# Where the row maxima of the next head group are turned, and when two of its stack loads are issued

## The chip, the cores and the metric

The kernel runs on one core of a Trainium2 chip. The metric is device time in microseconds of a whole execution. Engines are named as in the profile: PE is TensorE (PEld its weight loads), DVE is VectorE, ACT is ScalarE, POOL is GpSimd, and SP is SyncE, which issues most DMAs. ACT issues one kind of DMA in the part treated here, the shift rows.

## The reference

A small language model tower on 8 sequences of 1024 tokens, width 256. Three stages follow each other: token features (an embedding lookup joined with interpolated spectral features), one causal attention layer with 16 heads of 16 dimensions and rotary positions, and a mixture of 8 experts with top 2 routing. The change lies in the attention, which is:

```
q = apply_rope(x @ Wq.T + bq);  k = apply_rope(x @ Wk.T + bk);  v = x @ Wv.T + bv
scores = where(causal, einsum('bqhd,bkhd->bhqk', q, k) / sqrt(D), -inf)
out    = einsum('bhqk,bkhd->bqhd', softmax(scores), v) @ Wo.T + bo
```

The softmax subtracts each query row's maximum before the exponential.

## The kernel before, in words

**Stages.** `features`, `attention` and `experts` run one after the other. Within `attention` the 8 sequences run in order, one `body` each, and every engine has its own program, written out by hand; semaphores tie them together. In the body of sequence b the rest of sequence b-1 (`post`: output projection, second normalisation, router logits) and the start of sequence b+1 (`pre`: embedding, first normalisation, q, k, v, rotary turn) are woven in as extra pieces of work. The body of sequence 0 has no `post`, that of sequence 7 no `pre`.

**Groups, steps, tiles.** The 16 heads of a sequence are 4 groups of 4. A group has 5 steps (`NSTEP`), with 4, 4, 4, 4 and 2 score tiles, 18 tiles in all, numbered 0 to 17 here. For each tile the tensor engine writes a 128 x 1024 score tile to one of two `st` banks (`score_tile`, lines 1061 and 1064), and ScalarE takes the exponential into `probs` (line 736); a tile may be written only when the exponential of the tile two before it is done. The products of the probabilities with v (`pv`, line 1082) follow a step later, in the second and third tile of a step.

**Operand stacks.** q and k stand in SBUF as stacks of split bf16 terms, `qs` and `ks`, 96 partitions for a group. The stacks of a sequence are made by POOL's rotary turns (four turns a sequence, lines 520 to 538), stored to DRAM (`parts`, line 561), and loaded group by group with six DMAs (`stacks`, line 605): q and k, each with 48, 32 and 16 partitions of 8 KB, 1.5 MB a group. The loads for group g of the next sequence wait until the scores of group g of this sequence are done, since they take its place; those for group 0 also wait for the stored parts.

**Maxima of the next group.** The row maxima can't be had from the score tile itself, so during group g the tensor engine also computes the scores of group g+1 into a ring of three PSUM banks (`max_bank`, lines 1035 and 1039), and DVE reduces each bank (`maxima`, line 850): 38 banks a group. `max_quota` spreads them over tiles 2 to 15 (`MAX_FROM`, `MAX_TILES`). The ring is shared with all other small products. When the last bank is reduced, DVE's `shift` chain (lines 857 to 864) joins the maxima and splits them into two bf16 parts, the tensor engine turns them (`max_turn`, line 1046), DVE copies the result to `mT` (line 867), and ACT issues a DMA that writes them as two further rows of `qs`, partitions 96 and 97 (`shift_rows`, line 753). These are the shift rows: with the rows of -1 in `ks` they subtract the maximum inside the score matmul, which contracts over 98 rows. So the first score tile of a group waits for the shift rows of that group (`m_rows`). `max_turned` says in which tile the turn stands: tile 17, the second of the last step.

**SP's order in a body** sets when transfers start, since SP works its list in order and waits where an item isn't ready:

```
stacks(b, 3); load_ids(b+1); load_hp(b-1); store_h(b+1); store_h2(b-1)
store_parts(b+1) x2; store_xn2(b-1); store_parts(b+1) x2
stacks(b+1, 0); stacks(b+1, 1); stacks(b+1, 2)
```

`load_ids` (line 579) brings the next sequence's token ids to `e_lhs`; DVE compares them with the partition's number in tile 3 of group 0 (`embedding_operands`, line 844), and the tensor engine's embedding products follow from tile 4 on (line 998). `store_xn2` (line 622) waits for the second normalisation of the sequence before, which DVE finishes in tile 3 of group 2 (line 839). `load_hp` brings the residual rows for the output projection.

Of the kernel before, what the change touches and what calls it, by code (L numbers as in the profile page):

```python
# [36 lines left out]
GH, NG = 4, 4  # L37
# [34 lines left out]
NSTEP = len(HEAD_TILES)  # L72
# [29 lines left out]
MAXB = max_banks()  # L102


MAX_FROM, MAX_TILES = 2, 14


def max_quota(tile_no):
# [34 lines left out]
def max_turned(s, k, pre):  # L143

    g, t = divmod(s, NSTEP)
    return g + 1 if (t, k) == (NSTEP - 1, 1) and (g + 1 < NG or pre) else None


def turns_of(s, post):
# [17 lines left out]
def body_uses(pre, post):  # L167
    r = []
    for s in range(STEPS):
        for k in range(TILES_OF_STEP[s % NSTEP]):  # L170
            g, ms = max_range(s, k, pre)
            r += [("max", g, m) for m in ms]
            if max_turned(s, k, pre) is not None:
                r.append(("mT", max_turned(s, k, pre)))
            r += extra_uses(s, k, pre, post)
        r += [("turn", g, half) for g, half in turns_of(s, post)]
    return r
# [82 lines left out]
def wait_for(eng, sem, value):  # L260

    if not isinstance(value, int) or value > 0:
        eng.wait_ge(sem, value)
# [127 lines left out]
def attention(nc, scratch, keep, x_tok, emb, pb, wq, bq, wk, bk, wv, bv, wo, bo, wr, c_interp, c_rope):  # L391
    ctx = ExitStack()
    with ctx:
# [3 lines left out]
        def sem(name):  # L397
            return ctx.enter_context(nc.semaphore(name))

        def psum(name, shape):  # L400
# [56 lines left out]
        max_joined, m_hi, m_diff, m_parts, m_rows = (  # L457
            sem("max_joined"), sem("m_hi"), sem("m_diff"), sem("m_parts"), sem("m_rows"))
# [96 lines left out]
        def store_parts(eng, b, i, c):  # L555

            rot_sem, start = turn_start(b, i, c)
            eng.wait_ge(rot_sem, start + ROT)
            eng.nop(nofuse=True)
            dst = scratch["parts"][bass.ds(b, 1), i, :, :, :, c * 512:(c + 1) * 512]  # L560
            eng.dma_start(dst.rearrange("o s (f d) h t -> (d h) (o s f) t", f=2),
                          (early_parts if b == 0 and (i, c) in FIRST_ROT else parts[:]).rearrange("p s f t -> p (s f) t")
                          ).then_inc(parts_out[i], 16)
# [3 lines left out]
        def _(sp):  # L567
# [7 lines left out]
            def load_ids(rg, b):  # L575

                wait_for(sp, ring_filled, rg.start[0])
                sp.nop(nofuse=True)
                sp.dma_start(ids, x_tok[b:b + 1, :].to_broadcast([V, T])).then_inc(ids_in, 16)
                if b:  # L580
                    sp.dma_start(e_rhs[V:V + NFRAME, DEMB:D], scratch["z"][b]).then_inc(z_in, 16)

            def store_h(rg, b):
                wait_freed(sp, rg, ("emb", 3))
                sp.nop(nofuse=True)
                sp.dma_start(rows_of("h", b), h[:]).then_inc(h_out, 16)

            def stacks(b, g):

                if g == 0:  # L590
                    for i in range(2):
                        sp.wait_ge(parts_out[i], 16 * 2 * (b + 1))
                        sp.nop(nofuse=True)

                wait_for(sp, st_done, (b - 1) * NTILES + (g + 1) * TILES_OF_GROUP)
                sp.nop(nofuse=True)

                for row, term, n in ((0, 0, 3), (3, 1, 2), (5, 2, 1)):
                    for i, buf in enumerate((qs, ks)):
                        terms = (slice(0, n), slice(term, term + 1))[i]  # L600
                        src = scratch["parts"][bass.ds(b, 1), i, terms, :, g * GH:(g + 1) * GH, :]
                        src = src.rearrange("o s d h t -> (o s) d h t")
                        if i == 1:
                            src = src.to_broadcast([n, HD, GH, T])
                        sp.dma_start(buf[row * HD:(row + n) * HD, g, :, :], src).then_inc(stack_in[g], 16)

            def load_hp(b):
                wait_for(sp, h2_out, 16 * b)
                sp.nop(nofuse=True)
                sp.wait_ge(h_out, 16 * (b + 1))  # L610
                sp.nop(nofuse=True)
                sp.dma_start(hp[:], rows_of("h", b)).then_inc(hp_in, 16)

            def store_h2(rg, b):
                wait_freed(sp, rg, ("wo", 3))
                sp.nop(nofuse=True)
                sp.dma_start(rows_of("h2", b), hp[:]).then_inc(h2_out, 16)

            def store_xn2(b):
                sp.wait_ge(normed[1], NT * (b + 1))  # L620
                sp.nop(nofuse=True)
                sp.dma_start(rows_of("xn2", b), xn[:]).then_inc(xn2_out, 16)

            def body(b, rg, pre, post):
                stacks(b, 3)
                if pre:
                    load_ids(rg, b + 1)
                if post:
                    load_hp(b - 1)
                if pre:  # L630
                    store_h(rg, b + 1)
                if post:
                    store_h2(rg, b - 1)
                if pre:
                    for i, c in TURN_ORDER[:2]:
                        store_parts(sp, b + 1, i, c)
                if post:
                    store_xn2(b - 1)
                if pre:
                    for i, c in TURN_ORDER[2:]:  # L640
                        store_parts(sp, b + 1, i, c)
                    for g in range(3):
                        stacks(b + 1, g)

            rg = Ring("pro")
# [11 lines left out]
            for g in range(3):  # L657
                stacks(0, g)
            body(0, Ring("first"), True, False)

            body(1, Ring("mid", 1), True, True)
            for b in range(2, B - 1):
                body(b, Ring("mid", b), True, True)
# [48 lines left out]
        def _(act):  # L712
# [42 lines left out]
            def body(b, rg, pre, post):  # L755
                done = 0
                for s in range(STEPS):
                    for k in range(TILES_OF_STEP[s % NSTEP]):
                        exps(b, s, k, done)
                        done += 1  # L760
                        if k == 1:
                            for g, half in copied_in(s, post):
                                copy_sums(b, g, half)
                        for use in extra_uses(s, k, pre, post):
                            if by_act(use):
                                evac(rg, use, b + 1 if use in PRE_USES.get((s, k), []) else b - 1)
                        if max_turned(s, k, pre) is not None:
                            shift_rows(rg, max_turned(s, k, pre))
# [903 lines left out]
```

## Time and profile before

| | us |
|---|---|
| median of 3 runs | 2600.55 (2597.68 to 2600.72) |
| the profiled execution | 2594.87 |
| its span, first to last instruction | 2593.0 |
| PE busy / PEld busy | 1807.6 / 1080.0 |
| DVE busy | 1283.1 |
| ACT busy | 795.6 |
| POOL busy | 704.2 |
| mean granted clock of TensorE | 0.854 of full speed |

Busy times are sums over the whole span; what a stage is worth is read from its own windows and waits. Idle time "before" an instruction is the time in which its engine did nothing ahead of it, with what ended it. SPq and ACTq rows are DMA issues, not transfers. Attention takes the span from about 70 to 1990 us, the experts the rest. All times of rows are microseconds from the start of the span.

### The profile page before, as it was taken

To read this page: it belongs to the slowest core of one execution; us is meant where nothing else is said; L and a number is where in the kernel's file an instruction comes from. 1 tells how busy PE (TensorE), PEld (TensorE's weight loads), DVE (VectorE), ACT (ScalarE), POOL (GpSimd) and SP (SyncE) were. 2 spreads that over 40 slices of the span, in tenths; PEclk is the share of its full clock that TensorE was granted. 3 is DMA by queue.
4 is the path that set the end of the run, shared out by engine and by line. 5 is a ranking of instruction groups with operands and counts; after the bars stand their busy time and mean duration, and the time that the engine had idled before them with its cause. 6 is when DMAs were issued, how large, how long until landed. Compare 5 with 4: busy or idle time off the path is not lost. (4 is left out here: it accounts for less than half of the span.)

```text
span 2593.0 us, 31874 instructions
## 1 busy us (share of the span) xinstructions
PE 1807.6 (70%) x11931; PEld 1080.0 (42%) x11932; DVE 1283.1 (49%) x2620; ACT 795.6 (31%) x946; POOL 704.2 (27%) x624
## 2 busy tenths in 40 slices
PE   7526876896786689769668876975985279999000
PEld 7302433443443344335334433542443168888000
DVE  3555544674554466545546644563763921111333
ACT  2103433443343344334334433342443111111000
POOL 0400610250061016006201700430000343320776
PEclk9957988998898899889879988997997579999555
DMA  0241132123114201321420132132011023421665
GB/s 19 72 112 43 38 86 46 46 69 77 43 42 103 58 33 66 74 62 42 97 63 33 54 86 62 42 87 69 18 34 51 0 65 94 82 84 57 182 180 156
DMA packets 113067, 176.65 MB, mean 68 GB/s; under 512 B 12756, under 2 KB 97748, under 8 KB 106598
## 3 DMA queue, kind: packets, MB, share of 16 engines
q1 hardware_dynamic: 91622, 138.63, 19.7%
q0 software_dynamic: 9984, 27.28, 4.7%
q10 hardware_dynamic: 11328, 8.92, 1.0%
q8 instruction: 89, 1.46, 0.2%
q14 instruction: 44, 0.36, 0.0%
HBM read 104.89 MB, written 69.38 MB: 67 GB/s over the span
## 5 line engine op out<-in xcount | busy, mean ns | idle before, releaser
L850 DVE TENSOR_REDUCE mx<-ring 128x1 f32<-128x512 f32 (+3 forms) x1216 | 731.4, 656 | 686.0 <-PE ring L1039 556.2
L736 ACT ACTIVATE probs<-st 128x1024 f32<-128x1024 f32 x576 | 574.5, 1023 | 789.5 <-PE st L1064 455.5
L1061 PE MATMUL st<-qs,ks 98*128 98x512 bf16 (+3 forms) x1536 | 414.3, 347 | 272.4 <-DMA qs<-mT 263.5
L1035 PE MATMUL ring<-ks,qs 96*128 96x512 bf16 (+3 forms) x1536 | 427.7, 341 | 87.5 <-DMA ks<-parts 46.6
L1061 PEld LDWEIGHTS st<-qs,ks 98*128 98x128 bf16 x1536 | 153.7, 103 | 405.8 <-DMA qs<-mT 296.7
L1082 PE MATMUL pv<-probs,vals 128*17 128x512 f32 (+3 forms) x3072 | 303.1, 514 | 0.6 <-ACT sums L748 0.6
L1035 PEld LDWEIGHTS ring<-ks,qs 96*128 96x128 bf16 x1536 | 154.0, 101 | 310.1 <-DVE mx L850 131.4
L691 POOL TENSOR_TENSOR hp<-hp,bo_sb 128x2048 f32<-128x2048 f32 x8 | 36.2, 4519 | 759.3 <-DMA hp<-h_rows 759.3
L1039 PE MATMUL ring<-b 128*128 128x128 bf16 x1024 | 205.8, 228 | 0.0
L1064 PE MATMUL st<-b 128*128 128x128 bf16 x1024 | 205.6, 232 | 0.0
L520 POOL TENSOR_TENSOR rot<-qk,rope 128x512 f32<-128x512 f32 x29 | 36.7, 1265 | 522.7 <-ACT qk L726 519.9
L1506 PE MATMUL hbk<-xT,wg_sb 128*128 128x256 f32 x640 | 146.7, 383 | 1.8 <-DVE xT L1384 1.8
L1479 PE MATMUL ybk<-wd_sb,hT 128*128 128x256 f32 x640 | 144.0, 379 | 0.0
L1082 PEld LDWEIGHTS pv<-probs,vals 128*17 128x17 f32 x3072 | 72.2, 99 | 166.6 <-issue 162.9
L1375 DVE COPY ys<-ybk 128x512 f32<-128x512 f32 x40 | 27.7, 692 | 230.1 <-PE ybk L1479 230.1
L1479 PEld LDWEIGHTS ybk<-wd_sb,hT 128*128 128x128 f32 x640 | 121.6, 190 | 16.5
L1506 PEld LDWEIGHTS hbk<-xT,wg_sb 128*128 128x128 f32 x640 | 120.1, 192 | 17.6 <-issue 2.5
L1431 ACT ACTIVATE hT<-hbk 128x512 f32<-128x512 f32 x80 | 47.8, 597 | 255.7 <-PE hbk L1506 255.7
L1064 PEld LDWEIGHTS st<-b 128*128 128x128 bf16 x1024 | 106.7, 104 | 37.0 <-issue 17.9
L1039 PEld LDWEIGHTS ring<-b 128*128 128x128 bf16 x1024 | 105.1, 103 | 6.6
L1574 POOL DMA_INDIRECT xs<-xn,xidx x80 | 76.8, 960 | 42.4 <-POOL xidx L1570 30.2
L729 ACT ACTIVATE xnT<-ring 128x512 f32<-128x512 f32 x96 | 55.4, 597 | 72.2 <-PE ring L975 71.7
(173 smaller groups left out, 2130.4 us busy)
## 6 DMA issues: line engine op xcount, KB each, us to landing
parts<-parts_sb SPq DMA_DIRECT2D x29, 768.0 KB, 3.8
qs<-parts SPq DMA_DIRECT2D x32, 384.0 KB
ks<-parts SPq DMA_DIRECT2D x32, 384.0 KB
yslot<-ys SPq DMA_DIRECT2D x40, 256.0 KB, 2.1
h_rows<-h SPq DMA_DIRECT2D x8, 1024.0 KB, 4.4
qs<-parts SPq DMA_DIRECT2D x32, 256.0 KB
ks<-parts SPq DMA_DIRECT2D x32, 256.0 KB
hp<-h_rows SPq DMA_DIRECT2D x8, 1024.0 KB, 20.6
```

The costliest lines, as they stand in the source:

```text
L729: nc.scalar.activation(xnT[:, :, 256 * k:256 * (k + 1)], src.rearrange("p (c t) -> p c t", c=2), ACT.Copy).then_inc(ring_freed_act, 1)
L736: nc.scalar.activation(probs[:, done % NPROB, :], st[done % 2][:], ACT.Exp, scale=SCALE).then_inc(exp_done, 1)
L850: nc.vector.tensor_reduce(dst, src, AX.X, ALU.max).then_inc(ring_freed_dve, 1)
L1035: mm = nc.tensor.matmul(bank[:, n * w:(n + 1) * w], qs[0:STACK, g % NG, h_, P * i:P * (i + 1)], ks[0:STACK, g % NG, h_, k0:k0 + w], start= ...
L1039: mm = nc.tensor.matmul(bank[:, o:o + P], identb, mask_q, start=False, stop=True)
L1061: mm = nc.tensor.matmul(tile[:, o + col:o + col + w], ks[0:STACK + 2, g, h_, P * j:P * (j + 1)], qs[0:STACK + 2, g, h_, q0:q0 + w], start= ...
L1064: mm = nc.tensor.matmul(tile[:, o + col:o + col + P], identb, mask_k, start=False, stop=True)
L1082: mm = nc.tensor.matmul(pv[32 * h_:32 * h_ + VW, q0:q0 + w], vals[:, b % 2, j, g * GH + h_, :], prob_tile(s, h_)[:, col:col + w], start=fi ...
L1431: nc.scalar.activation(hT[:, m % 2, 2 * f:2 * f + 2, :].rearrange("p f t -> p (f t)"), hbk[2 * (m % 2) + f][:], ACT.Silu).then_inc(h_made, 1)
L1479: mm = nc.tensor.matmul(yb_[m % 2][:, t * D:(t + 1) * D], hT[:, m % 2, f, t * P:(t + 1) * P], wd_sb[:, m // NU, f, :], start=(f == 0), sto ...
L1506: mm = nc.tensor.matmul(hbk[2 * (m % 2) + f // 2][:, (f % 2) * 256:(f % 2) * 256 + 256], wg_sb[:, c, f * P:(f + 1) * P], xT[:, m % 2, c, : ...
L1574: nc.gpsimd.indirect_dma_start(xs[:, m % NXS, t, :], None, scratch["xn2"], bass.IndirectOffsetOnAxis(xidx[:, m % NXS, t:t + 1].bitcast(U32 ...
```

## The change

Two things. First, the maxima of the next group are spread over tiles 1 to 13 in place of 2 to 15, and the shift chain, the turn, the copy and the DMA of the shift rows stand in tile 15 (the fourth tile of the last step but one) in place of tile 17. Second, SP waits, between the stack loads of the next sequence's group 0 and those of its groups 1 and 2, until the shift rows of this sequence's group 3 have landed. The prologue's own maxima, turn and stack loads for sequence 0 are as before.

```diff
-MAX_FROM, MAX_TILES = 2, 14
+MAX_FROM, MAX_TILES = 1, 13
...
 def max_turned(s, k, pre):
     g, t = divmod(s, NSTEP)
-    return g + 1 if (t, k) == (NSTEP - 1, 1) and (g + 1 < NG or pre) else None
+    return g + 1 if (t, k) == (NSTEP - 2, 3) and (g + 1 < NG or pre) else None
...
                     for i, c in TURN_ORDER[2:]:
                         store_parts(sp, b + 1, i, c)
-                    for g in range(3):
+                    stacks(b + 1, 0)
+                    sp.wait_ge(m_rows, 16 * NG * (b + 1))
+                    for g in (1, 2):
                         stacks(b + 1, g)
```

On PE at the end of group 3 of a sequence the order before was, from the last banks of maxima (L1035) over the scores (L1061) to the turn (L1046) and the pv products (L1082); the last step's four rows of L1061 and L1064 stand four times, of which the first two and the last two are shown, and L1108 turns the sums of a half group:

```order
L1035 MATMUL ring<-ks,qs 128x512
L1039 MATMUL ring<-b 128x128
L1108 MATMUL ring<-ident,sums 128x128 x4
L1061 MATMUL st<-qs,ks 128x384
L1064 MATMUL st<-b 128x128
...
L1061 MATMUL st<-qs,ks 128x128
L1064 MATMUL st<-b 128x128
L1046 MATMUL ring<-b,mparts 64x128
L1082 MATMUL pv<-probs,vals 17x512 x8
L1061 MATMUL st<-qs,ks 128x512
```

and in the changed kernel, where all lines from the diff's last hunk on are two further down:

```order
L1037 MATMUL ring<-ks,qs 128x512
L1041 MATMUL ring<-b 128x128
L1063 MATMUL st<-qs,ks 128x512 x2
L1066 MATMUL st<-b 128x128
L1084 MATMUL pv<-probs,vals 17x512 x8
L1063 MATMUL st<-qs,ks 128x512 x2
L1066 MATMUL st<-b 128x128
L1048 MATMUL ring<-b,mparts 64x128
L1110 MATMUL ring<-ident,sums 128x128 x4
L1063 MATMUL st<-qs,ks 128x384
```

The turn now has two whole score tiles between it and the last bank of maxima, and the scores of the last step, tiles 16 and 17, behind it; before, it stood behind all of them.

On SP, in the changed kernel, the last of the parts stores and the first and second stack of the next sequence:

```order
L561 DMA parts<-parts_sb 128x6x512 [waits rot_pool] x2
L605 DMA qs<-parts 48x4096 [waits q_parts_out,k_parts_out,st_done]
...
L605 DMA ks<-parts 16x4096
L605 DMA qs<-parts 48x4096 [waits m_rows,st_done]
L605 DMA ks<-parts 48x1x4096
```

Before, the second stack's first load stood at the same place and had `[waits st_done]` alone; SP's list is otherwise the same.

## Rows read from the trace of the kernel before

**Rows 1.** Waits over the whole span: who waited for whom: total us, times, longest us.
```profile
PEld st L1061 <- DMA qs<-mT: 296.7, 32, 20.3
...
PEld ring L1035 <- DVE mx L850: 131.4, 268, 4.2
...
PE ring L1046 <- issue: 53.1, 30, 3.8
```

**Rows 2.** Windows: length, busy us (instructions) of PE PEld DVE ACT POOL, PEclk, DMA share, GB/s.
```profile
822.00:839.10 17.10, 0.03 (x4) 0.00 (x0) 0.00 (x0) 0.00 (x0) 0.00 (x0) 0.66 0.29 85
839.10:873.20 34.10, 31.91 (x249) 15.92 (x249) 24.54 (x46) 18.68 (x20) 0.00 (x0) 0.92 0.09 31
873.20:892.50 19.30, 2.06 (x18) 0.44 (x19) 0.22 (x1) 0.21 (x1) 0.00 (x0) 0.64 0.70 139
```

**Rows 3.** Timeline, ends of groups 0 and 1: start us, us, engine, line, operation [idle before].
```profile
716.16 0.22 PE L1046 MATMUL ring<-b,mparts 128*64 128x128 bf16 x1 [1.60 <-issue]
...
717.44 0.56 ACTq L753 DMA_DIRECT2D qs<-mT  x1
...
719.83 0.39 PE L1061 MATMUL st<-qs,ks 98*128 98x512 bf16 x1 [0.59 <-DMA qs<-mT]
...
776.53 0.29 PE L1046 MATMUL ring<-b,mparts 128*64 128x128 bf16 x1 [3.69 <-issue]
```

**Rows 4.** Timeline, end of one sequence and start of the next.
```profile
872.20 0.30 SPq L605 DMA_DIRECT2D qs<-parts  x1
...
873.66 0.53 ACTq L753 DMA_DIRECT2D qs<-mT  x1
...
875.98 0.55 SPq L579 DMA_DIRECT2D e_lhs<-x_tok  x1
...
892.46 0.61 PE L1061 MATMUL st<-qs,ks 98*128 98x512 bf16 x1 [17.25 <-DMA qs<-mT]
...
902.14 0.77 DVE L844 TENSOR_SCALAR e_lhs<-e_lhs,iota 64x1024 f32<-64x1024 int32 x1
...
903.43 0.92 PE L998 MATMUL ring<-e_rhs,e_lhs 82*128 82x256 f32 x3 [0.70 <-DVE mx L850]
```

**Rows 5.** Timeline, from the first score of group 2 to that of group 3.
```profile
779.96 0.39 PE L1061 MATMUL st<-qs,ks 98*128 98x512 bf16 x1
...
788.45 0.36 SPq L622 DMA_DIRECT2D xn<-xn  x1
...
806.37 0.32 SPq L605 DMA_DIRECT2D qs<-parts  x1
...
820.47 0.56 ACTq L753 DMA_DIRECT2D qs<-mT  x1
...
839.12 0.61 PE L1061 MATMUL st<-qs,ks 98*128 98x512 bf16 x1 [17.09 <-DMA qs<-mT]
```

**Rows 6.** The tile e_lhs: landing of the token ids.
```profile
DMA to landing us min/median/max: 3.5/18.8/20.7
```

**Rows 7.** The page, part 5: the reductions of the maxima.
```profile
L850 DVE TENSOR_REDUCE mx<-ring 128x1 f32<-128x512 f32 (+3 forms) x1216 | 731.4, 656 | 686.0 <-PE ring L1039 556.2
```

**Rows 8.** Timeline, prologue: first stack load, first maxima.
```profile
152.07 0.32 SPq L605 DMA_DIRECT2D qs<-parts  x1
...
176.99 0.27 PE L1035 MATMUL ring<-ks,qs 96*128 96x128 bf16 x1 [46.65 <-DMA ks<-parts]
```

**Rows 9.** Timeline, sequence 0 to 1, and sequence 6 to 7.
```profile
327.09 0.61 PE L1061 MATMUL st<-qs,ks 98*128 98x512 bf16 x1
...
339.95 0.32 SPq L605 DMA_DIRECT2D qs<-parts  x1
...
443.08 1.13 PE L998 MATMUL ring<-e_rhs,e_lhs 82*128 82x256 f32 x4 [0.67 <-DVE mx L850]
...
1701.55 0.39 PE L1061 MATMUL st<-qs,ks 98*128 98x512 bf16 x1
...
1814.13 0.61 PE L1061 MATMUL st<-qs,ks 98*128 98x512 bf16 x1 [18.05 <-DMA qs<-mT]
```

## The prediction

> **What bounds the kernel now.** I read the waits of the whole span first. One stands out on the tensor engine: 296.7 us in 32 waits, 20.3 at most, before the first score matmul of a head group, until the DMA of the shift rows had landed [rows 1]. 32 is the number of head groups (8 sequences of 4), so it is one wait per group; but it is uneven, and windows and timelines show where it lies. The windows of one sequence [rows 2] have two stretches in which the tensor engine does next to nothing: 17.1 us ahead of group 3 (822.0 to 839.1), and 19.3 us ahead of the next sequence's group 0 (873.2 to 892.5) with 2.1 us of work. Ahead of a group 1 the rows land 2.4 us after their issue, and the engine waits 0.6 [rows 3]. The difference is what else the DMA engines carry: at the two long places six stack loads (1.5 MB a group) went out around the rows, which land 18.8 and 18.7 us after their issue [rows 4, 5].
>
> So three things are to be had: the rows' own latency (earlier turn), the stack loads in their way (the hold), and the tensor engine's wait at the turn for the vector engine's shift chain, 53.1 us in all [rows 1].
>
> **The change, part by part.** Positions below are microseconds after the first score of group 2 of a sequence (779.96 in the rows shown), because the chain that decides runs from there into the next sequence's group 0. No operation is added; one SP wait is, in each sequence but the last.
>
> *Earlier turn, at the end of group 3.* Now SP issues the stack loads for the sequence's last group at 872.20, when the last score tile is done, and the rows follow at 873.66 [rows 4]. After, the rows go out when the exponential of tile 15 is done; tile 17 may start only then (two score banks), and its matmuls and SP's reaction lie between that and the stack issue. The rows are ahead by about a microsecond, and should land as in [rows 3], in 2.4 us, under the 2.1 us of pv work that the engine does there anyway. That alone would remove the whole gap; but something else is late next. Behind the six stack loads SP issues the next token ids (875.98), which land 18.8 us after issue in the median [rows 4, 6]: 22.6 after the first stack load. Now the vector engine asks for them 9.7 us after the first score (902.14), when they are long there. With the first score some 17 us earlier it stops at that operation, in tile 3; the ring's three banks fill, and the tensor engine stops ahead of the embedding matmuls, which come 1.3 us after the start of the ids operation (902.14 to 903.43). The stack loads can't go out earlier, since they wait for the last score tile. **The ids become the end of this chain.**
>
> *The hold, ahead of group 3.* The next sequence's group 0 stack goes out 26.4 after group 2's first score (806.37), behind the xn store (788.45) and two parts stores [rows 5]. The xn store waits for the vector engine's normalise of tile 3. With maxima from tile 1 on, three more reductions precede it, 656 ns in the mean [rows 7], small ones here: I take 1.6, so 28.0. How long this stack takes alone no row shows. From below: 20.3, from the first issue of such a stack until the rows among it had landed (872.20 to 892.46) [rows 4]. From above: 24.9, the first stack of the run, with three more behind it (152.07 to 176.99) [rows 8]. Nothing follows it now, so I take the middle, 22.5: it lands at 50.5. The rows go out at about 37.5, three microseconds sooner than now (820.47), into this transfer. With the other stacks held nothing follows, so they land with its end. First score of group 3 at 51, against 59.2 now.
>
> The Trainium skill (DMA: Bandwidth & Descriptors, Queues, rings and completion order) has each DMA engine turn between its rings a packet at a time, so that rows from another queue share the engine with a stack and are not behind all of it. By that rule they could land before the stack does; the maxima of tile 1 need the stack itself, so an estimate from it changes the sum by two score tiles, some 2 us, at seven places: 14 less.
>
> *Who waits behind the hold.* SP's next items are stacks 1 and 2 alone. Stack 1 goes out at 51 and, at 24.9 us, lands at 76; the maxima of the next group 0 need it at 88. Stack 2 is needed a group later. Covered, with 12 us to spare.
>
> *One sequence, summed.* Group 3 from first score to the next stack issue: 33.1 (839.12 to 872.20); 51 + 33.1 = 84.1. Ids 22.6 later: 106.7. Embedding matmuls at 108.1. Now they start at 903.43, which is 123.5. Gain 15.4; I use 15. This piece occurs five times (sequence 1 to 2, up to 5 to 6): 75.
>
> *Sequence 0 to 1.* No xn store there: the stack goes out 12.9 after group 2's first score (327.09 to 339.95) and lands at 35.4; group 3 starts at 36; embedding matmuls at 93.1, against 116.0 now (443.08) [rows 9]. Gain 22.9.
>
> *Sequence 6 to 7.* Sequence 7 loads no ids. First score at 84.1 + 2 (pv) = 86, against 112.6 (1701.55 to 1814.13) [rows 9]. Gain 26.6.
>
> *Start of sequence 0.* Its rows are turned in the prologue, which the change leaves alone: nothing.
>
> *The turn's own wait.* At the ends of groups 0 and 1 the tensor engine waits 1.6 and 3.7 us for the chain [rows 3]. After, tiles 14 and 15 without maxima stand between the last bank and the turn, but group 0 has other vector work there. Bounds: 0 and 5.3 a sequence. I take 2 for seven sequences, 14, and 5 for the three ends inside sequence 7.
>
> *Maxima in 13 tiles instead of 14.* In group 3 the vector engine is busy 24.5 of 34.1 us, the tensor engine 31.9 [rows 2]. The same 38 banks come 8% denser and the tail is emptier; I cost it at nothing, covered by the tensor engine's work; if that cover goes, see the last rival.
>
> *Clock.* In the windows with the gaps the granted clock is 0.66 and 0.64, between the levels of 1.2 and 2.4 GHz, and in group 3 after its gap 0.92: of 34.1 us, 5.5 at the half level, 2.7 us of full-speed work lost [rows 2]. Two idle stretches of 8 to 12 us remain in a sequence, so I credit no clock. The Trainium skill (TensorE: Matmul & The Clock Gate, HAM oscillation) speaks against hoping for more: every wait that is long enough pays the cold start again, however much shorter it has become. If instead all 13 restarts went, 35 us more would be gained.
>
> Sum: 75 + 22.9 + 26.6 + 14 + 5 = 144. The profiled execution took 2594.87 us (span 2593.0), 0.2% under the median of the three runs, 2600.55. Against the profiled one the sum gives 2451, against the median **2457**.
>
> **The rivals.**
> 1. *The ids don't bind.* If they landed before the vector engine asks, the embedding matmuls would come at 86 + 11.0 (892.46 to 903.43) = 97 instead of 108.1, six times: 67 less, 2390. Against it: 18.8 us is the median of eight landings; the shortest, 3.5, is in the prologue with no stack ahead [rows 6].
> 2. *The rows of group 3 stay late.* If they need their 18.7 us from issue in spite of the hold, group 3 starts at 56 and not 51: six times 5, 2487. For it: beside a stack no row here shows them faster.
> 3. *The turn is early in the code only.* If the shift chain ends late in tile 15, the rows fall behind the stack loads at a sequence's start, as now: first score at 84.1 + 20.3, embedding 11.0 later, 115.4 and not 108.1, six times, and 18.4 for sequence 7: 62 more, 2519.
> 4. *The ring becomes the bound, and the kernel slower.* Three banks feed 38 reductions a group. The maxima's weight loads wait 131.4 us for the vector engine, 268 times [rows 1], among 1216 banks [rows 7]: 0.49 each. If with 2.9 banks a tile in place of 2.7 half of the banks waited so, that is 298: 167 more, 2624. It decides from 0.12 us more per bank (144/1216). Against it: 9.6 us of vector idle time in group 3's window [rows 2].
>
> **How the numbers follow.** Forecast 0.64, rival 1 0.07, rival 2 0.15, rival 3 0.10, rival 4 0.04. The forecast's own bounds: the stack alone at 20.3 or 24.9 (14 us either way over six), the turn's wait (14 up, 23 down), the 1.6 (10): about 2428 to 2487. Up to 2502 takes in rival 2 with its scatter; rivals 1, 3 and 4 stay out, some 0.2. A measurement here tells 0.2% (5 us) from no change. Only rival 4 and what I overlook lead to no gain: faster 0.95, same 0.02, slower 0.03.
>
> **What would show it.** Right: at a sequence's start rows that land within 3 us of issue, and in their place a stop at the embedding's ids operation, some 12 us, in sequences 1 to 6 alone; group 3's first score about 51 after group 2's; the wait for rows down from 296.7 to some 80 us, nearly all of it ahead of group 3 and at sequence 0. Wrong: no stop at the ids, the reductions' wait grown, or stack 1 late for group 0's maxima.

## The result, and the profile after

The changed kernel takes **2441.77 us** in the median of four runs (2440.43 to 2449.22); the kernel before took 2599.11 beside it (2595.23 to 2600.72). The ratio is 0.9403, 95% interval 0.938 to 0.9425: 157 us less. The prediction was 2457 in 2428 to 2502.

| | before | after |
|---|---|---|
| the profiled execution, us | 2594.87 | 2440.43 |
| its span, us | 2593.0 | 2438.5 |
| PE busy / DVE busy, us | 1807.6 / 1283.1 | 1820.0 / 1275.4 |
| mean granted clock of TensorE | 0.854 | 0.872 |

The work is the same (11931 PE instructions in both, 2620 on DVE), and the engines are busy as long as before. What went is waiting. From here on, line numbers of the changed kernel are two higher than in the rows of before, past the change. The waits of the changed kernel, in the columns of [rows 1]:

```profile
PEld ring L1037 <- DVE mx L852: 122.3, 299, 3.8
...
PE ring L1000 <- DVE mx L852: 77.6, 21, 13.9
DVE e_lhs L846 <- DMA e_lhs<-x_tok: 68.8, 7, 13.0
...
PEld st L1063 <- DMA qs<-mT: 54.1, 14, 15.8
...
PE ring L1048 <- issue: 21.2, 14, 1.9
```

The wait for the shift rows fell from 296.7 us in 32 waits to 54.1 in 14. A new one stands beside it: VectorE's stop at the token ids, 68.8 us (66.1 in six stops of 8.0 to 13.0 at the starts of sequences 1 to 6; the other 2.7 lie ahead of sequence 0, in the kernel before too), and the tensor engine's at the embedding products behind it (L1000, up to 13.9). The tensor engine's wait at the turn fell from 53.1 to 21.2. The same sequence as in [rows 2 to 5] on the timeline of the changed kernel, from the first score of group 2 to the next sequence's embedding products:

```profile
733.53 0.39 PE L1063 MATMUL st<-qs,ks 98*128 98x512 bf16 x1
...
744.16 0.36 SPq L622 DMA_DIRECT2D xn<-xn  x1
...
761.78 0.32 SPq L605 DMA_DIRECT2D qs<-parts  x1
...
775.97 0.53 ACTq L755 DMA_DIRECT2D qs<-mT  x1
...
782.26 0.39 PE L1063 MATMUL st<-qs,ks 98*128 98x512 bf16 x1 [2.54 <-DMA qs<-mT]
...
811.73 0.56 ACTq L755 DMA_DIRECT2D qs<-mT  x1
...
813.73 0.30 SPq L605 DMA_DIRECT2D qs<-parts  x1
...
817.35 0.55 SPq L579 DMA_DIRECT2D e_lhs<-x_tok  x1
...
817.57 0.39 PE L1063 MATMUL st<-qs,ks 98*128 98x512 bf16 x1 [2.08 <-DMA qs<-mT]
...
834.72 0.74 DVE L846 TENSOR_SCALAR e_lhs<-e_lhs,iota 64x1024 f32<-64x1024 int32 x1 [8.00 <-DMA e_lhs<-x_tok]
...
836.12 0.80 PE L1000 MATMUL ring<-e_rhs,e_lhs 82*128 82x256 f32 x1 [8.95 <-DVE mx L852]
```

Group 3 now waits 2.5 us for its rows, not 17.1, and the next sequence 2.1, not 17.3. The rows at a sequence's start (811.73) stand 2.0 us ahead of the stack loads (813.73), where they stood behind them. The ids go out as before behind the stacks, 3.6 us after the first, and stop VectorE for 8.0 us here. The windows of the three stretches of [rows 2], then the rest of the next group 0 from its embedding products on:

```profile
779.80:782.30 2.50, 0.04 (x1) 0.04 (x2) 0.00 (x0) 0.00 (x0) 0.00 (x0) 1.00 0.05 16
782.30:815.50 33.20, 31.80 (x265) 14.86 (x265) 24.71 (x47) 18.88 (x20) 0.00 (x0) 1.00 0.46 101
815.50:817.60 2.10, 0.03 (x1) 0.04 (x2) 0.00 (x0) 0.00 (x0) 0.00 (x0) 1.00 0.82 207
...
836.10:885.60 49.50, 42.98 (x267) 24.55 (x267) 32.33 (x85) 20.03 (x26) 4.51 (x1) 0.90 0.13 44
```

### The profile page after: what moved, and what is told of

It reads as the page before. It is cut to its first block and busy times, and to the rows that moved or that the text cites. A ratio compares the mean times of both kernels' runs of the same rounds, so it can differ in the third digit from the quotient of the medians.

```text
span 2438.5 us, 31860 instructions
## 1 busy us (share of the span) xinstructions
PE 1820.0 (75%) x11931; PEld 1088.6 (45%) x11932; DVE 1275.4 (52%) x2620; ACT 796.3 (33%) x946; POOL 705.7 (29%) x624
## 5 line engine op out<-in xcount | busy, mean ns | idle before, releaser
L1037 PE MATMUL ring<-ks,qs 96*128 96x512 bf16 (+3 forms) x1536 | 437.1, 346 | 84.8 <-DMA ks<-parts 46.4
L1063 PE MATMUL st<-qs,ks 98*128 98x512 bf16 (+3 forms) x1536 | 407.6, 342 | 46.8 <-DMA qs<-mT 42.1
L1084 PE MATMUL pv<-probs,vals 128*17 128x512 f32 (+3 forms) x3072 | 296.1, 505 | 0.6 <-ACT sums L750 0.6
L1037 PEld LDWEIGHTS ring<-ks,qs 96*128 96x128 bf16 x1536 | 156.3, 102 | 289.4 <-DVE mx L852 122.3
L1066 PE MATMUL st<-b 128*128 128x128 bf16 x1024 | 199.7, 226 | 0.0
L1433 ACT ACTIVATE hT<-hbk 128x512 f32<-128x512 f32 x80 | 47.8, 597 | 255.2 <-PE hbk L1508 255.2
L1000 PE MATMUL ring<-e_rhs,e_lhs 82*128 82x256 f32 x128 | 43.8, 479 | 97.2 <-DVE mx L852 77.6
L1576 POOL DMA_INDIRECT xs<-xn,xidx x80 | 77.1, 963 | 42.4 <-POOL xidx L1572 30.2
## 6 DMA issues: line engine op xcount, KB each, us to landing
hp<-h_rows SPq DMA_DIRECT2D x8, 1024.0 KB, 20.5
```

The costliest lines, as they stand in the source:

```text
L1037: mm = nc.tensor.matmul(bank[:, n * w:(n + 1) * w], qs[0:STACK, g % NG, h_, P * i:P * (i + 1)], ks[0:STACK, g % NG, h_, k0:k0 + w], start= ...
L1063: mm = nc.tensor.matmul(tile[:, o + col:o + col + w], ks[0:STACK + 2, g, h_, P * j:P * (j + 1)], qs[0:STACK + 2, g, h_, q0:q0 + w], start= ...
L1066: mm = nc.tensor.matmul(tile[:, o + col:o + col + P], identb, mask_k, start=False, stop=True)
L1084: mm = nc.tensor.matmul(pv[32 * h_:32 * h_ + VW, q0:q0 + w], vals[:, b % 2, j, g * GH + h_, :], prob_tile(s, h_)[:, col:col + w], start=fi ...
L1433: nc.scalar.activation(hT[:, m % 2, 2 * f:2 * f + 2, :].rearrange("p f t -> p (f t)"), hbk[2 * (m % 2) + f][:], ACT.Silu).then_inc(h_made, 1)
L1576: nc.gpsimd.indirect_dma_start(xs[:, m % NXS, t, :], None, scratch["xn2"], bass.IndirectOffsetOnAxis(xidx[:, m % NXS, t:t + 1].bitcast(U32 ...
```

## The experiments

Each ratio is to runs of the kernel before that were made beside the run (medians 2596.4 to 2598.9 us).

**1. The turn alone.** The changed kernel without the hold.

```diff
-                    stacks(b + 1, 0)
-                    sp.wait_ge(m_rows, 16 * NG * (b + 1))
-                    for g in (1, 2):
+                    for g in range(3):
                         stacks(b + 1, g)
```

> The early turn and the 13 tiles stay, the hold is taken out, so stacks 1 and 2 of the next sequence go out right behind stack 0 as before. Theory (each part does its own place): the rows ahead of group 3 are issued some 42 us after group 2's first score into three stacks and need about 17.5 us again, so group 3 starts at about 60 and not 49, seven times some 10 us: 2515, with the ids stop of about 11 us in sequences 1 to 6 as in the changed kernel. Rival (the early turn does it all, the hold is idle): group 3 at 49 and 2442 as in the changed kernel.

Measured: 2526.64 us, 0.9708 (0.9687 to 0.973), 12 above the expected 2515 and far from the rival's 2442. Its waits:

```profile
PEld st L1061 <- DMA qs<-mT: 122.1, 8, 16.6
...
DVE e_lhs L844 <- DMA e_lhs<-x_tok: 80.8, 7, 13.5
```

Eight waits for rows are left: seven ahead of a group 3 (13.2 to 15.6 us) and the one of sequence 0. At the start of sequences 1 to 7 there is none, as the rows land 2.3 to 2.4 us after their issue there. The turn alone is worth 72 us and does nothing for group 3, which still starts 58.6 to 60.6 us after group 2 in sequences 1 to 5 (before: 57.1 to 59.5).

**2. The hold alone.** The kernel before with SP's new wait, maxima and turn as they were.

```diff
-                    for g in range(3):
+                    stacks(b + 1, 0)
+                    sp.wait_ge(m_rows, 16 * NG * (b + 1))
+                    for g in (1, 2):
                         stacks(b + 1, g)
```

> The kernel before, with the hold alone: turn in tile 17 and 14 tiles of maxima as before. Theory: group 3's rows, issued 40.5 us after group 2's first score, find only stack 0 in their way, which lands at about 46 to 47, so group 3 starts at 47 in place of 59, and at sequence 0 some 12 us sooner: about 80 us off 2599, 2520; the gaps of 17 to 19 us at the start of sequences 1 to 7 stay, and there is no stop at the ids. Rival (the hold is idle): 2599.

Measured: 2507.4 us, 0.9646 (0.9599 to 0.9692), 13 under the expected 2520. Its waits:

```profile
PEld st L1063 <- DMA qs<-mT: 207.1, 32, 20.3
...
PE ring L1048 <- issue: 53.1, 30, 3.8
```

Group 3 starts 45.5 to 47.0 us after group 2 in sequences 1 to 5, with 2.2 to 4.9 us of waiting left in sequences 1 to 6; the starts of sequences wait 17.1 to 19.4 us as before, and no ids wait appears. The two parts are worth 72 and 91 us alone and 157 together: they act on different gaps and nearly add up.

**3. The ids ahead of the stacks.** If the ids set the end of the chain, a sequence gets shorter when they don't queue behind 1.5 MB.

```diff
 def body(b, rg, pre, post):
-    stacks(b, 3)
     if pre:
         load_ids(rg, b + 1)
+    stacks(b, 3)
```

> The changed kernel, with the next token ids issued by SP ahead of the six stack loads for group 3 and not behind them. Theory (the ids behind the stacks are what ends the chain at a sequence's start): the ids land some 4 us after issue, the vector engine's wait for them (68.8 us) goes, the embedding matmuls come about 11.5 us sooner in six sequences: 2442 - 69 = 2373. Rival (the stop at the ids hides another wait, such as the held stack 1, the ring or the residual rows): less than half of that, 2410 to 2442.

Measured: 2357.32 us, 0.9074 (0.9054 to 0.9095). The ids land 3.6 to 9.0 us after issue, VectorE no longer waits for them in any body, and the embedding products follow 8.9 us after the first score of sequences 3 to 6 (changed kernel: 18.5 to 22.0). Windows of one group 0, to its embedding products and from there to group 1:

```profile
786.00:794.90 8.90, 7.94 (x79) 4.75 (x79) 6.48 (x12) 5.29 (x6) 0.00 (x0) 1.00 0.80 181
794.90:841.30 46.40, 39.89 (x267) 23.80 (x267) 32.20 (x85) 20.00 (x26) 4.52 (x1) 0.96 0.17 58
```

The second stretch runs the same 267 matmuls as 836.10 to 885.60 of the changed kernel, in 46.4 us and not 49.5, at a granted clock of 0.96 in place of 0.90; in sequences 1 to 6 it takes 46.5 to 47.8 us, in the changed kernel 49.5 to 50.7. So the stop costs more than its length: what follows it runs slower. The run beat the expected 2373 by 16; about 10 of these came in sequence 0, where the group 3 stack now waits behind the ids (issue at 204.6 us, not 181.5) and so the first rows land 4.6 us after issue, not 15.2.

**4. Fourteen tiles of maxima, not thirteen.** The changed kernel with the quota running up to the tile before the turn.

```diff
-MAX_FROM, MAX_TILES = 1, 13
+MAX_FROM, MAX_TILES = 1, 14
```

> The changed kernel with the 38 banks of maxima over tiles 1 to 14 in place of 1 to 13; the turn stays in tile 15. Tells what the denser banks cost. Theory (the density is covered by the tensor engine): 2442 within 5 us. Rival (the ring is near its bound): 10 to 30 us faster. Against both: with one score tile fewer between the last bank and the turn the tensor engine waits longer there, 1 to 2 us a group, 2470 to 2500.

Measured: 2451.88 us, 0.9432 (0.9416 to 0.9447), 10 us above the changed kernel; the intervals overlap (0.938 to 0.9425 there), so these 10 us are not clear of noise. Neither the theory's 2442 within 5 nor the 2470 to 2500 came, and the rival's 10 to 30 us less did not come at all. Its waits:

```profile
PEld ring L1037 <- DVE mx L852: 102.0, 246, 3.9
...
PE ring L1048 <- issue: 28.9, 14, 2.5
```

The ring waits 20 us less and the turn 8 more: fewer banks a tile, but the last one stands nearer to the turn. So the denser spread isn't what limits the changed kernel: with it eased the kernel was no faster.

**5. The xn store behind the group 0 stack,** on top of run 3, so that this stack goes out sooner.

```diff
-                if post:
-                    store_xn2(b - 1)
                 if pre:
                     for i, c in TURN_ORDER[2:]:
                         store_parts(sp, b + 1, i, c)
                     stacks(b + 1, 0)
+                if post:
+                    store_xn2(b - 1)
+                if pre:
                     sp.wait_ge(m_rows, 16 * NG * (b + 1))
```

> This is the kernel with the ids ahead of the last group's stack loads (2357.3 us), and the store of xn moved behind the next sequence's group 0 stack. My theory: the wait that is left ahead of group 3 (0.8 to 4.0 us a sequence, 19 us over seven, rows landing 4.5 to 7.7 us after their issue) is there because that stack goes out 28.2 us after group 2's first score, behind the xn store, and is still in flight when the rows are issued. Without the store ahead of it it goes out some 13 us after (as in sequence 0 of the kernel before, 12.9), lands near 33, and the rows, issued near 42, land in 2.3 us: no wait ahead of group 3 in sequences 1 to 6, 15 us less, some 2342 (sequence 0 has no xn store and stays). Rival: the time only moves, because group 3's maxima or the next turn are bound by something else (the vector engine): rows in 2.3 us but the time within 5 us of 2357. A second rival: the stack, loaded earlier, meets the parts stores or the xn store and lands late: no change in where the rows land.

Measured: 2350.26 us, 0.9059 (0.9043 to 0.9074), not to be told from run 3; some 2342 was expected. The rows came as foretold (2.3 to 2.4 us in sequences 1 to 6, no wait ahead of group 3), yet group 3 starts 49.8 to 50.9 us after group 2, where run 3 had 47.5 to 50.0. The first rival holds: group 2 itself became longer. VectorE's normalise in it, by the costliest groups of that stretch, in run 3 and in this run:

```profile
L841 DVE TENSOR_SCALAR xn<-hp,mv,rstd 128x256 f32<-128x256 f32 x6 | 3.9, 694 | 0.0
```

```profile
L842 DVE TENSOR_SCALAR xn<-hp,mv,rstd 128x256 f32<-128x256 f32 x6 | 6.8, 1172 | 0.0
```

With SP free earlier, one of POOL's rotary turns no longer waits (in run 3, 11 us for a parts store) and runs into these six instructions. Run 3's timeline, then this run's:

```profile
1302.36 0.72 DVE L841 TENSOR_SCALAR xn<-hp,mv,rstd 128x256 f32<-128x256 f32 x2
...
1312.37 1.04 POOL L532 CAST parts_sb<-turned 128x1024 bf16<-128x1024 f32 x1 [11.48 <-DMA parts<-parts_sb]
```

```profile
1295.64 2.12 POOL L534 TENSOR_TENSOR rot<-turned,parts_sb 128x1024 f32<-128x1024 f32 x1
...
1295.77 3.31 DVE L842 TENSOR_SCALAR xn<-hp,mv,rstd 128x256 f32<-128x256 f32 x2
```

Where POOL doesn't run, two such take 0.72 us (run 3). The six instructions took 2.9 us longer in the sequence shown, group 2, from its first to its last score tile, 3.2 to 3.9 in sequences 1 to 6. That the first brought about most of the second is likely, but no run parts the two.

**6. Stack 2 later,** on top of run 5.

```diff
                     load_ids(rg, b + 1)
+                sp.wait_ge(m_rows, 16 * (NG * b + 1))
+                stacks(b, 2)
                 stacks(b, 3)
...
                     sp.wait_ge(m_rows, 16 * NG * (b + 1))
-                    for g in (1, 2):
-                        stacks(b + 1, g)
+                    stacks(b + 1, 1)
...
-            for g in range(3):
+            for g in range(2):
                 stacks(0, g)
```

> On top of the kernel with ids first and the xn store moved: the stack of group 2 of a sequence is not loaded with that of group 1 but after the shift rows of that sequence's group 0 have landed (sequence 0 too, in the prologue). My theory: what is left at the starts of sequences (rows that land 3.8 to 7.4 us after issue, with gaps up to 3.7 us, and 4.9 us in sequence 0) is the held stack 2, which is in flight until about 2 us before the rows land. Moved, the rows land in 2.3 us at every start, the gaps go: some 10 to 13 us less than the run without this move. Rival: the held stacks do not delay the rows, the ids just issued do: rows at starts stay at 4 to 7 us and the time stays within 4 us. If stack 2 became late for the maxima of group 2 in its turn, slower, with a wait of the tensor engine for the stack in tile 1 of group 1; it has some 60 us, which I think enough.

Measured: 2397.06 us, 0.9241 (0.9225 to 0.9256), 47 slower than run 5. The rows did land in 2.3 to 2.5 us at every start from sequence 1 on: it was the held stack 2 that delayed them. The price was elsewhere. SP's next item, the residual rows for the output projection, stood behind two stacks instead of one, and POOL's sum on them came 38.6 us after group 0's first score (20.5 in run 5). On the timeline:

```profile
1231.42 4.49 POOL L695 TENSOR_TENSOR hp<-hp,bo_sb 128x2048 f32<-128x2048 f32 x1 [109.14 <-DMA hp<-h_rows]
...
1236.02 0.69 DVE L900 TENSOR_TENSOR hp<-ring,hp 128x512 f32<-128x512 f32 x1 [7.24 <-POOL hp L695]
```

**7. That load first,** on top of run 6: `load_hp` ahead of `stacks(b, 2)`.

> The run before this one, with the stack of group 2 loaded after the rows of group 0, had its rows in 2.3 us at every start as expected, and was 47 us slower than the run without that move: group 0 of a sequence took 61.5 us from first to last score tile, not 54.2 (sequence 7: 58.4, not 41.8). My theory: the load of the residual rows hp, next on SP behind the two stacks of groups 2 and 3, now lands some 18 us later (POOL's wait for it grew from 91 to 109 us in a sequence), and the output projection waits with the tensor engine (7.2 us of VectorE waiting for POOL's hp there). Here the same kernel with that one load issued ahead of the two stacks: group 0 back to 54 us (42 in sequence 7), no wait of VectorE for POOL's hp, rows still in 2.3 us, so the gaps at the starts saved without the price: some 2340 to 2348. Rival: it is the two stacks themselves, in flight during group 0, that hold group 0 back: it stays at 61 us and the time near 2397.

Measured: 2363.47 us, 0.9098 (0.9082 to 0.9114): 34 back of 47. Sequence 7's group 0 is at 41.8 us again, but in sequences 1 and 3 to 6 it takes 58 to 59. Neither theory has it whole. The timeline shows why:

```profile
1184.61 1.75 DVE L854 TENSOR_REDUCE mx<-ring 128x1 f32<-128x384 f32 x3 [0.28 <-PE ring L1043]
...
1184.76 4.51 POOL L695 TENSOR_TENSOR hp<-hp,bo_sb 128x2048 f32<-128x2048 f32 x1 [76.26 <-DMA hp<-h_rows]
...
1186.28 3.54 DVE L848 TENSOR_SCALAR e_lhs<-e_lhs,iota 64x1024 f32<-64x1024 int32 x1
```

POOL's sum now runs just when VectorE reaches the ids operation, which takes 3.54 us in place of 0.73 and ends 0.55 us after POOL's sum.

**8. That load between the two stacks:** `stacks(b, 2)`, `load_hp`, `stacks(b, 3)`.

> In the run with hp loaded ahead of the two stacks (2363.5 us) sequence 7's group 0 came back to 41.8 us, but the others only to 58.4, not 54.2. There POOL's sum on hp (4.51 us) ran 6 us after group 0's first score, and VectorE's ids operation, which ran inside it, took 3.54 us in place of 0.73; the tensor engine waited 3.7 us ahead of the embedding matmuls for the vector engine. My theory: the two engines share a way to SBUF, and it is this meeting alone that costs the 4 us. Here hp goes out between the two stacks, so that it lands some 10 us later: POOL's sum after the ids operation, that operation back to 0.73 us, group 0 to 54 us, some 25 us less: 2338. Rival: the stacks in flight slow group 0 as such: the ids operation is quick, and group 0 still 57 us or more; the time within 5 us of 2363.

Measured: **2335.34 us**, 0.8986 (0.8966 to 0.9006), the best version found, 106 under the changed kernel. Its timeline, one group 0:

```profile
1168.94 1.75 DVE L854 TENSOR_REDUCE mx<-ring 128x1 f32<-128x384 f32 x3 [0.28 <-PE ring L1043]
...
1170.61 0.73 DVE L848 TENSOR_SCALAR e_lhs<-e_lhs,iota 64x1024 f32<-64x1024 int32 x1
...
1189.26 4.53 POOL L695 TENSOR_TENSOR hp<-hp,bo_sb 128x2048 f32<-128x2048 f32 x1 [93.69 <-DMA hp<-h_rows]
```

The ids operation and POOL's sum are apart, group 0 takes 54 us again (52.6 to 54.3 in sequences 1 to 6), and 2338 was expected. The two stacks are in flight during group 0 here too, so they don't slow it as such. Moving one load by one place in SP's list was worth 28 us.

## Why the prediction was right, and where its sizes were off

The chain was the forecast's: rows late because of the stacks around them, then the ids as the new end. By spans, between the starts of the embedding products (226.7, 443.1, 1594.6 us before; 229.2, 416.2, 1471.9 after) and sequence 7's first score (1814.1; 1664.3), the forecast's turn terms put into their places:

| piece | foretold | measured |
|---|---|---|
| start to sequence 0's embedding products | 0 | -2.5 |
| on to sequence 1's | 22.9 + 2 | 29.4 |
| on to sequence 6's (five pieces) | 75 + 10 | 95.8 |
| on to sequence 7's first score | 26.6 + 2 | 27.1 |
| on to the end | 5 | 4.7 |
| sum | 144 | 154.5 |

**One sequence, step by step** (after group 2's first score; foretold, then measured in the sequence shown): stack 0 issued 28.0, 28.3; landed 50.5, 48.4; group 3's first score 51, 48.7; next stack issue 84.1, 80.2; ids landed 106.7, 101.2; embedding products 108.1, 102.6. The sequence shown is one of the better ones; in the mean of the five, three terms were mis-sized to the careful side:
- *The stack alone.* I took 22.5, the middle of 20.3 and 24.9. It lands 18.9 to 20.5 us after issue: just below and at the lower bound [rows 4]. The upper one was a stack with others behind it [rows 8], a different case. In the mean 19.5, so 3.0 less than taken: the largest of the misses.
- *Group 3's length.* I took 33.1 and credited no clock. In the sequence shown, with an idle stretch of 2.5 us ahead of it, group 3 was granted 1.00, not 0.92 [rows 2], and took 31.5 to the next stack issue. Over sequences 0 to 6 the clock in its first 33 us was 1.00 behind waits of 0.7 to 2.5 us (three of them) and 0.91 to 0.95 behind waits of 2.9 to 4.3 (four), much as behind the 15 to 17 us of the kernel before (0.90 to 0.95); in run 3 it was 0.95 behind 2.0 us as well. So the mean is 32.1, and only 1.0 of the miss lies here.
- *The ids.* I took 22.6 after the first stack load; here 21.0, in the mean 22.0.

The five sequences gain 19.0 us each in this part (123.0 to 104.1 in the mean), where I had 15. The stack was also issued 0.6 us later than foretold.

**The turn's own wait** was foretold at 19 us and fell by 32 in the waits, but gave nothing in sequences 2 to 6: from the embedding products to group 2 they take 107.3 us in the mean, before 107.1. Group 1 is 3 us shorter (56.9 for 60.0), and the stretch of group 0 before it 3.3 longer in the mean, 1.4 in the sequence shown, at 0.90 and not 0.93. Of the kernel before:

```profile
903.43:951.50 48.07, 42.48 (x272) 24.55 (x272) 35.55 (x102) 20.07 (x26) 0.00 (x0) 0.93 0.13 45
```

Run 3 shows what the ids hide: without that stop it is 104.4. And sequence 0, which the ids do not stop, got more than foretold: 93.6 for 100.3. The term that failed is the 2 us a sequence, paid away by the stop's aftermath. So the total came out nearer than its parts, and that is luck in part: over the five sequences the stack, group 3 and the ids gave some 20 us more than foretold, and of the turn's 10 about 1 came.

**"Rows within 3 us at a sequence's start"** was wrong as a sign: they land 2.4 to 6.9 us after issue. I had sent the held stacks out at group 3's first score and asked only when they were needed, not what they would run into; stack 2 landed at 816.4, some 5 us after those rows were issued. Runs 1 and 6 show it to be the cause: without the hold these rows land in 2.3 to 2.4 us, with stack 2 moved away in 2.3 to 2.5. It cost little here, 0 to 3.2 us a start. The rows ahead of group 3 were also issued later than foretold (42.4, not 37.5), since group 2 became longer (last section); the stack's landing covered it.

**The rivals.** *Ids don't bind* (2390): fell, 66.1 us of stops in sequences 1 to 6 alone; run 3 then reached 2357 when they were made not to bind. *Rows of group 3 stay late* (2487): fell, they land 4.4 to 8.0 us after issue. *Turn early in the code only* (2519): fell, 2.0 us ahead of the stacks. *The ring becomes the bound* (2624): fell, its wait went down (131.4 to 122.3), with the same 655 ns a reduction.

*Do the rows pass a stack?* By the rule that the prediction names (the Trainium skill, DMA: Bandwidth & Descriptors, Queues, rings and completion order), each DMA engine turns between its queues, so that rows from another queue need not be behind all of a stack. Here, in the seven bodies with stack 0 alone in flight, they landed 0.2 to 0.4 us *after* it: the 14 us did not come. Yet in the kernel before they did pass one: they landed 5.6 to 7.4 us ahead of stack 1 in sequences 1 to 6, though all of its loads had been issued before them (in the rows shown the last of these at 813.96, the rows at 820.47; landed: rows 839.1, stack 1 846.5 by the trace's completion counts). Run 1 has the same. Why they don't pass stack 0 was not tried.

## What to carry to other kernels

A small transfer that something waits for should go out ahead of the large ones in flight around it, or be given a quiet time by holding the large ones; then ask which small transfer is next in the line: here it was the ids, then the residual rows. When a load is moved, follow every later item of its queue to its reader, and look whether the reader now runs beside another engine that slows it. Of two bounds for a transfer, take the row in which the same things are in flight.

## What the runs showed of the hardware that I had not expected

**VectorE beside POOL.** One VectorE operation from SBUF took 0.73 us alone (run 8) and 2.2 to 3.9 with POOL's two-input sum running (run 7, six sequences). Three reductions from PSUM just ahead of it, mostly inside the same sum, took 1.75 us in both runs. The Trainium skill (SBUF — State Buffer, SBUF: two separate sides) says that the two engines share a pair of ports as an exclusive lock: a GpSimd operation, or a VectorE operation in a mode that uses two ports or with two inputs in SBUF, holds it for the whole instruction, and the other is blocked. The trace agrees: the operation began 1.2 to 2.9 us after the start of the sum and ended 0.55 us after its end in all six. Which of the skill's two cases this operation is, no run shows. Run 8 put the two apart and was 28 us faster.

**A stack that is long at its end.** The windows of the changed kernel over stack 0 in flight, 761.78 to 781.9, with the DMA share last but one in a row:

```profile
761.78:769.80 8.02, 8.02 (x54) 3.15 (x53) 4.24 (x7) 2.89 (x4) 0.00 (x0) 0.65 0.69 126
769.80:781.90 12.10, 9.84 (x77) 3.97 (x75) 5.83 (x15) 6.59 (x7) 0.00 (x0) 1.00 0.15 50
```

For the last 12 of its 20 us the 16 DMA engines are busy for 15% (14 to 16% in all seven bodies), so the stack, and the rows that land with it, did not wait for the engines as a whole. Which of the six loads are left at the end, and whether cutting them otherwise would shorten them, was not tried.

**A clock that fell in a busy engine.** Group 2 took 44.3 us from first to last score tile, before 38.9. Windows of the changed kernel around the router logits, 32 matmuls of 8 columns each, 755.5 to 760.9:

```profile
755.40:760.90 5.50, 5.43 (x33) 5.43 (x34) 1.21 (x3) 0.13 (x1) 2.28 (x2) 0.66 0.39 132
760.90:768.00 7.10, 7.10 (x40) 2.58 (x43) 3.54 (x6) 1.62 (x2) 0.00 (x0) 0.54 0.77 142
```

The engine is busy throughout, and yet the granted clock falls to 0.66 and then 0.54, near the lower of its levels (1.2 of 2.4 GHz). In the kernel before, the same 32, from 798.9 on, stood among more wide products, and the clock was 0.91 and 0.74:

```profile
798.90:804.50 5.60, 5.60 (x46) 4.07 (x46) 2.55 (x5) 1.75 (x2) 3.06 (x2) 0.91 0.27 89
804.50:809.00 4.50, 4.50 (x29) 1.33 (x26) 2.54 (x5) 1.22 (x2) 0.00 (x0) 0.74 0.64 158
```

The other sequences agree: over these 32 matmuls alone the clock was 0.64 to 0.80 in all seven, before 1.00 in six of seven, with 0.76 over the 7 us behind them. Here this is hidden behind stack 0's landing. What in the new order of the products brings it about was not isolated.
